# Reordering the closing steps of a two-stage recurrent recommender kernel

### Which function is being tuned?

```python
def gru_step(h, x):                       # first recurrence, over t
    gi = x @ gru_W_ih.T + gru_b_ih
    gh = h @ gru_W_hh.T + gru_b_hh
    r = sigmoid(i_r + h_r); z = sigmoid(i_z + h_z)
    n = tanh(i_n + r * h_n)
    h_new = (1 - z) * n + z * h
...
unit = concatenate([hs, cand_t, hs - cand_t, hs * cand_t])
a = prelu(unit @ att_W1 + att_b1); a = prelu(a @ att_W2 + att_b2)
att = sigmoid(a @ att_W3 + att_b3)        # one score per row and step
def aug_step(h, (x, s)):                  # second recurrence, over hs
    cat = concatenate([x, h])
    r = sigmoid(cat @ aug_Wr + aug_br); u = sigmoid(cat @ aug_Wu + aug_bu)
    h_hat = tanh(concatenate([r * h, x]) @ aug_Wh + aug_bh)
    u = s * u
    h_new = (1 - u) * h + u * h_hat
z1 = prelu(bn(concatenate([u_e, c_e, h_final]) @ dnn_W1 + dnn_b1))
z2 = prelu(bn(z1 @ dnn_W2 + dnn_b2))
return z2 @ dnn_W3 + dnn_b3
```

### What was edited?

The last steady step (T - 1) keeps its update gate in PSUM like the others. In the closing steps TensorE does the reset products of both halves before the update products of both halves; the x parts of the next step are issued within the step before it; the attention products and the update gate's x part of step T come after its reset products. The bias, candidate and user terms of the dense layer move from T + 1 to T + 2, T + 3 and T + 4. ScalarE and VectorE do the attention's operations after those of the recurrence.

```diff
@@ -235,7 +235,7 @@
 
         def homed(i, k):
 
-            return exists(i, k) and not (isinstance(i, int) and RING * i + k == T - 1)
+            return exists(i, k)
 
         def pieces(gru):
 
@@ -570,17 +570,17 @@
                 if t == T:
                     act.wait_ge(fix_turned, 2)
                     nc.scalar.activation(user_t[:], ps_x[:], ACT.Copy).then_inc(fix_copied, 1)
-                if scores_later(i, k):
-                    make_score(group(i, k - 2))
                 for p, (cols, reset, _) in enumerate(pieces(False)):
                     act.wait_ge(ar_done, later(s, p))
                     nc.scalar.activation(ar[:, cols], reset[:, cols], ACT.Sigmoid, bias=col(AUG_R)).then_inc(ar_ready, 1)
                 aug_update(i, k)
-                if ends_group(i, k - 1):
-                    negative_parts(group(i, k - 1))
                 for p, (cols, _, source) in enumerate(pieces(False)):
                     act.wait_ge(ah_done, aug_count(s, p))
                     nc.scalar.activation(hhat[:, cols], source[:, cols], ACT.Tanh, bias=col(AUG_H)).then_inc(hhat_ready, 1)
+                if ends_group(i, k - 1):
+                    negative_parts(group(i, k - 1))
+                if scores_later(i, k):
+                    make_score(group(i, k - 2))
 
             def step(i, k):
                 if exists(i, k):
@@ -925,20 +925,20 @@
                 halves = tuple(enumerate(cols for cols, _, _ in pieces(False)))
                 if RING * i + k == T + 1:
                     scale_rest()
+                for p, cols in halves:
+                    aug_reset_term(i, k, cols, p, ar)
                 if ends_group(i, k - 1):
                     first_sum(group(i, k - 1))
                     first_output(group(i, k - 1))
-                for p, cols in halves:
-                    aug_reset_term(i, k, cols, p, ar)
                 scale(i, k)
                 for p, cols in halves:
                     aug_keep(i, k, cols)
-                if ends_group(i, k - 1):
-                    second_output(group(i, k - 1))
                 for p, cols in halves:
                     aug_take(i, k, cols, p)
                 for p, cols in halves:
                     aug_state(i, k, cols, p)
+                if ends_group(i, k - 1):
+                    second_output(group(i, k - 1))
 
             def step(i, k):
                 if exists(i, k):
@@ -1260,52 +1260,77 @@
                 if exists(i, k + 1):
                     update_input(i, k + 1)
 
+            def closing_reset_input(i, k):
+
+                s = RING * i + k - LAG
+                if s == WHOLE:
+                    pe.wait_ge(h_ready, T)
+                    pe.wait_ge(rh_ready, later(s - 1))
+                else:
+                    pe.wait_ge(ar_ready, later(s - 1))
+                for cols, reset, _ in pieces(False):
+                    exact(reset, W_ARX, h_hi[:, (k - LAG) % RING, :], h_lo[:, (k - LAG) % RING, :], True, False, cols)
+
+            def closing_update_input(i, k):
+
+                s = RING * i + k - LAG
+                pe.wait_ge(ah_ready if s == WHOLE else au_ready, s)
+                exact(ps_au, W_AUX, h_hi[:, (k - LAG) % RING, :], h_lo[:, (k - LAG) % RING, :], True, False)
+
+            def closing_new_input(i, k):
+
+                pe.wait_ge(hhat_ready, aug_count(RING * i + k - LAG - 1))
+                for cols, _, candidate in pieces(False):
+                    exact(candidate, W_AHX, h_hi[:, (k - LAG) % RING, :], h_lo[:, (k - LAG) % RING, :], True, False, cols)
+
+            def dnn_part(weight, moving, start=False):
+
+                for cols, ps in ((LEFT, ps_r), (RIGHT, ps_x)):
+                    mm(ps[:, cols], weight, moving[:, cols], start=start, stop=False)
+
             def closing_step(i, k):
 
                 t = RING * i + k
                 s = t - LAG
                 halves = pieces(False)
                 old = ah[:, (k - LAG - 1) % 2, :]
-                state_hi, state_lo = h_hi[:, (k - LAG) % RING, :], h_lo[:, (k - LAG) % RING, :]
-                if t == T + 1:
-
-                    pe.wait_ge(fix_copied, 2)
-                    pe.wait_ge(dnn_loaded, 48)
-                    pe.wait_ge(constants_set, 2)
-                    for cols, ps in ((LEFT, ps_r), (RIGHT, ps_x)):
-                        mm(ps[:, cols], bias_rows[:, 0:P], ones[:, cols], start=True, stop=False)
-                        mm(ps[:, cols], w[:, W_DU, :], user_t[:, cols], start=False, stop=False)
-                        mm(ps[:, cols], w[:, W_DC, :], cand_t[:, cols], start=False, stop=False)
-                pe.wait_ge(au_ready, s)
-                exact(ps_au, W_AUX, state_hi, state_lo, True, False)
-                if scores_later(i, k):
-                    attention_3(i, k - 2)
-                pe.wait_ge(hhat_ready, WHOLE)
                 if t == T:
-
                     pe.wait_ge(fix_gathered[0], 16 * NC)
+                    pe.wait_ge(hhat_ready, WHOLE)
                     turn(fix_rows[:, 0], ps_x, fix_turned)
-                    pe.wait_ge(h_ready, T)
-                    pe.wait_ge(rh_ready, later(WHOLE - 1))
-                pe.wait_ge(ar_ready, later(s - 1))
-                for cols, reset, _ in halves:
-                    exact(reset, W_ARX, state_hi, state_lo, True, False, cols)
-                if ends_group(i, k - 1):
+                    closing_reset_input(i, k)
                     attention_states(i, k - 1)
-                    attention_products(i, k - 1)
+                    closing_new_input(i, k)
                 for p, (cols, reset, _) in enumerate(halves):
                     pe.wait_ge(ah_ready, aug_count(s - 1, p))
                     mm(reset[:, cols], w[:, W_ARH, :], old[:, cols], start=False, stop=True).then_inc(ar_done, 1)
+                if t == T:
+                    attention_products(i, k - 1)
+                    closing_update_input(i, k)
+                for p, (cols, _, _) in enumerate(halves):
                     last = mm(ps_au[:, cols], w[:, W_AUH, :], old[:, cols], start=False, stop=p == 1)
                 last.then_inc(au_done, 1)
-                pe.wait_ge(hhat_ready, aug_count(s - 1))
-                for cols, _, candidate in halves:
-                    exact(candidate, W_AHX, state_hi, state_lo, True, False, cols)
+                if scores_later(i, k):
+                    attention_3(i, k - 2)
+                if s + 1 < T:
+                    closing_reset_input(i, k + 1)
                 for p, (cols, _, candidate) in enumerate(halves):
                     pe.wait_ge(rh_ready, later(s, p))
                     mm(candidate[:, cols], w[:, W_AHH, :], rh[:, cols], start=False, stop=True).then_inc(ah_done, 1)
                 if ends_group(i, k - 1):
                     attention_2(i, k - 1)
+                if s + 1 < T:
+                    closing_update_input(i, k + 1)
+                    closing_new_input(i, k + 1)
+                if t == T + 2:
+                    pe.wait_ge(fix_copied, 2)
+                    pe.wait_ge(dnn_loaded, 48)
+                    pe.wait_ge(constants_set, 2)
+                    dnn_part(bias_rows[:, 0:P], ones, True)
+                if t == T + 3:
+                    dnn_part(w[:, W_DC, :], cand_t)
+                if t == T + 4:
+                    dnn_part(w[:, W_DU, :], user_t)
 
             def step(i, k):
                 if exists(i, k):
```

### What does the profiler show before the change?

How to read it: one execution, slowest core, us unless ns; L and a number is a source line. 1 busy time by engine, 2 the same in 40 slices (tenths; PEclk the granted TensorE clock), 3 DMA queues, 4 the chain that set the end, 5 groups by cost and what they waited for, 6 DMA issues and landing times.

```text
span 530.1 us, 7231 instructions
## 1 busy us (share of the span) xinstructions
PE 510.6 (96%) x2129; PEld 347.5 (66%) x2129; DVE 465.7 (88%) x775; ACT 310.7 (59%) x503; POOL 319.2 (60%) x311
## 2 busy tenths in 40 slices
PE   3899999999999999999999999999999999999987
PEld 1454766766766766766766767767766767756674
DVE  5479899899999998998998998998998998998565
ACT  1455666666666566566656656665656656664453
POOL 6777776775775775776676666666766763511000
PEclk9999999999999999999999999999999999999999
DMA  5423773763853743753744655655436535302100
GB/s 119 52 56 46 168 137 68 158 103 64 167 96 77 167 84 96 139 88 111 121 95 124 114 79 136 108 95 135 93 90 145 90 86 130 40 2 80 41 0 1
DMA packets 126625, 50.36 MB, mean 95 GB/s; under 512 B 94678, under 2 KB 116567, under 8 KB 126604
## 3 DMA queue, kind: packets, MB, share of 16 engines
q1 hardware_dynamic: 119948, 36.47, 30.0%
q0 software_dynamic: 6656, 13.64, 17.2%
HBM read 38.97 MB, written 11.12 MB: 94 GB/s over the span
## 4 chain that ended last, share of the span: by engine, by line
PE 83%; DVE 8%; ACT 3%; issue 3%; DMA 2%; POOL 1%; DVEq 0%; ACTq 0%
PE ps_x L1082 6%; PE ps_z L992 4%; PE ps_z L994 4%; PE ps_z L993 4%; PE ps_au L993 4%; PE ps_au L992 4%; PE ps_au L994 4%; PE ps_a L1061 3%; PE ps_a L1058 2%; PE ps_nx L992 2%; PE ps_a L992 2%; PE ps_att L1104 2%; PE ps_att L1089 2%; PE ps_att L1100 2%; PE ps_r L992 2%
## 5 line engine op out<-in xcount | busy, mean ns | idle before, releaser
L353 POOL DMA_INDIRECT rows<-recent_emb,idx_now x152 | 148.8, 979 | 35.1 <-issue 27.6
L368 POOL TENSOR_TENSOR x_lo<-x_t,x_hi 128x512 fp32r<-128x512 f32 x42 | 54.4, 1294 | 71.8 <-ACT x_hi L427 71.8
L376 POOL TENSOR_TENSOR hc<-h,cand_t 128x512 f32<-128x512 f32 x44 | 57.7, 1311 | 39.3 <-DVE h_lo L756 38.0
L353 POOL DMA_INDIRECT rows<-recent_emb,idx_all x48 | 47.5, 990 | 15.9 <-issue 13.6
L453 ACT ACTIVATE ah_hi<-ah 128x512 fp32r<-128x512 f32 x44 | 27.8, 633 | 48.6 <-DVE ah L795 48.5
L432 ACT ACTIVATE r<-ps_r,bias_r 128x512 f32<-128x512 f32 x50 | 34.4, 688 | 34.6 <-PE ps_r L1034 29.4
L756 DVE TENSOR_TENSOR h_lo<-h,h_hi 128x512 fp32r<-128x512 f32 x50 | 35.0, 701 | 13.5 <-ACT h_hi L448 13.5
L448 ACT ACTIVATE h_hi<-h 128x512 fp32r<-128x512 f32 x50 | 31.5, 630 | 25.3 <-DVE h L749 24.4
L1082 PE MATMUL ps_x<-rh,w 128*128 128x512 f32 x88 | 44.9, 591 | 0.0
L443 ACT ACTIVATE n<-n_pre,sm 128x512 f32<-128x512 f32 x50 | 36.0, 720 | 12.2 <-DVE n_pre L725 12.2
L469 ACT ACTIVATE hhat<-ps_x,sm 128x512 f32<-128x512 f32 x44 | 30.3, 688 | 15.8 <-PE ps_x L1082 15.8
(11 more groups left out here) (254 smaller groups left out, 1420.4 us busy)
## 6 DMA issues: line engine op xcount, KB each, us to landing
score_all<-score_dram SPq DMA_DIRECT2D x50, 256.0 KB, 3.9
x_dram<-rows SPq DMA_DIRECT2D x42, 256.0 KB
x_square<-x_dram SPq DMA_DIRECT2D x168, 64.0 KB, 2.4
rows<-recent_emb,idx_now POOLq DMA_INDIRECT x152, 3.6
rows<-recent_emb,idx_all POOLq DMA_INDIRECT x48, 3.4
w<-weights SPq DMA_DIRECT2D x1, 512.0 KB, 4.1
w<-weights SPq DMA_DIRECT2D x1, 256.0 KB, 3.9
score_dram<-score SPq DMA_DIRECT2D x13, 8.0 KB
```

What stands on the lines that cost most here:

```text
L353: nc.gpsimd.indirect_dma_start(rows[:, k % RING, c, :], None, recent_emb, bass.IndirectOffsetOnAxis(ap=indices[:, c:c + 1], axis=0))\
L368: nc.gpsimd.tensor_tensor(x_lo[:, k % 2, :], x_t[:, k % 2, :], x_hi[:, k % 2, :].bitcast(fp32), ALU.subtract).then_inc(x_lo_ready, 1)
L376: nc.gpsimd.tensor_tensor(hc[:, k % G, :], h[:, k % RING, :], cand_t[:], ALU.mult).then_inc(hc_ready, 1)
```

### How long did it take before?

| | |
|---|---|
| median of 3 runs | 534.36 us (534.31 to 534.7) |
| profiled execution, its own time | 532.02 us |
| its span in the trace | 530.1 us |
| TensorE matmul busy | 510.6 us (96%) |
| VectorE busy | 465.7 us (88%) |
| ScalarE busy | 310.7 us (59%) |
| GpSimd busy | 319.2 us (60%) |
| granted clock, mean | 0.999 |

### What was predicted before the run?

The closing steps were taken as bound by the second recurrence's loop over TensorE, ScalarE and VectorE. The terms -0.85 - 3.1 + 0.6 + 0.85 + 0.5 sum to -2.0 us, so 532.3 us, range 530.5 to 533.7.

### What happened to the run time?

The edit hardly moved the run time (-0.3%).

| | before | after |
|---|---|---|
| median, 10 runs each | 533.97 us (532.05 to 534.7) | 532.50 us (530.14 to 532.77) |
| ratio | | 0.997, 95% interval 0.9956 to 0.9984 |
| profiled execution, its own time | 532.02 us | 532.64 us |
| its span | 530.1 us | 530.8 us |

A forecast was written before the change was run, and what follows sets the result against it.

The forecast's parts named there:

- the gate's return to PSUM: Last steady step: keep, 1.66 us with its gate from SBUF against 0.68 from PSUM, loses about 1 us; 0.85 is left.
- step T would shorten by 3.1 us, to 7.1: Step T, 10.18 us before: with dense terms, attention and x parts moved, it takes 7.1 us, a gain of 3.1.
- Its update gate also came later than said: Step T: its update gate comes about 0.4 us later, behind the attention products and an x part.
- T + 1 would pay 0.6 us: Step T + 1: the last attention product stands before the candidate's on TensorE, a loss of 0.6 us.
- the dense terms would lengthen T + 2 by 0.85 and T + 3 by 0.5 us: T + 2 and T + 3: the late candidate x part and dense terms behind it lose 0.85 and 0.5 us.
- pairing the halves: Plain steps: gains nothing, as the update gate still waits for four state products and VectorE's chain is the same.
- The way to the slower side: Closing steps: slow keep and dense, attention and late x parts paid in full eat 4 us, ending at 535.6; slower: 0.05.

### Why was the prediction right, and where its terms were off?

The main cause of the measured gain is that step T, the first step in which only the second recurrence is left, fell from 10.18 to 7.46 us in the traces. Before the change two things held it up together. On TensorE the dense layer's bias, user and candidate terms stood ahead of the next state product; with them put back there alone, the step took 10.83 us and the stretch from the last steady step's update gate to the end 51.31 us instead of 47.99 (about 1 us of that is a slower dense part at a fallen clock). On ScalarE and VectorE the attention's operations stood ahead of the candidate and of its share in the new state; with two of them, its negative parts and its second output, put back there alone, the step took 9.44 us and the stretch 50.06. Before the change that stretch took 49.53 us: either one put back costs more than the net gain of 1.54 us, so the change needed both.

Point by point, against the prediction of 532.3 us from terms that sum to -2.0:

- That the last steady step would gain by the gate's return to PSUM, 0.85 us: right in mechanism, too large. It brought 0.61. The operation keep, which forms (1 - u) * h, fell from 1.66 to 0.69 us, and with the gate in SBUF alone put back it was 1.66 us again and the stretch 0.60 longer. The rest of the 0.97 is hidden behind TensorE, whose attention product with the states and candidate x parts ended after the state was ready; step T then starts without a wait for the state.
- That step T would shorten by 3.1 us, to 7.1: right in mechanism, mis-sized by 0.36. It took 7.46 us, with TensorE busy all through, so TensorE's own work set its length. The prediction gave no sum for the 7.1, so which piece of that work it took too short stays open. Its update gate also came later than said: the sigmoid started 3.82 us into the step against 2.03 before, and 1.18 us later than before when counted from the last steady step's gate, where the prediction had 0.4. That cost nothing, as TensorE's work ended after the state was ready.
- What the prediction left out: the update gate's x part of step T used to run while TensorE waited for the last steady step's candidate. Now TensorE stands idle for 0.87 us there, and the x part takes 0.81 us inside step T, since with the gate in PSUM the code lets it wait until that gate has been used. So the gate's return to PSUM may have cost in step T about what it gained ahead of it; no run tested that.
- That T + 1 would pay 0.6 us for the attention product ahead of the candidate's: 0.72 measured. The trace agrees with the cause: ScalarE waited 1.60 us for the candidate's product, against 0.45 in T + 2. No run moved that attention product alone.
- That the dense terms would lengthen T + 2 by 0.85 and T + 3 by 0.5 us: 0.68 and 0.44 measured. With the dense terms left out both steps fell to 5.36 and 5.37 us, so the cost is theirs; the x part, which waits for the candidate just the same, costs nothing alone.
- That pairing the halves gains nothing in a plain step: right as far as a plain step is left to compare. Without the dense terms, steps in the new order took 5.36 and 5.37 us, as in the old one.
- The way to the slower side, a keep that stays slow and terms paid in full in every step, did not come: keep was fast, and T + 4 cost nothing.

The terms as measured sum to -1.54 us in the traces, and the medians differ by 1.47. That 532.3 came so close to the 532.50 us measured is partly luck: the prediction started from 534.36, the median of three runs, where ten runs gave 533.97, and this made up for most of a gain forecast about 0.5 us too large. The traces' own spans, 530.1 and 530.8 us, hide this, as the profiled execution after waited 1.58 us for an input DMA in the opening, where nothing was changed, and reached the last steady step 2.24 us later.

### What carries over to other kernels?

Work that is needed only later (here the dense layer's early terms) belongs where its engine waits anyway, not ahead of a product that the recurrence waits for: in the last closing step the user term cost nothing. In steps where TensorE has only about 0.3 us of slack (5.1 us busy of 5.36 without these terms) part of it is paid again, 0.68 of 1.05 us and 0.44 of 0.86 us here. When two engines hold up a step together, moving the work of one brings little until the other's is moved too: with only TensorE's work moved that step took 9.44 us, with only the attention's 10.83, with both 7.46, against 10.18 before. And compare traces from the first changed instruction on, not by their spans: the opening alone differed by more than the change was worth.

### What did the hardware show that was not expected?

**A VectorE operation with both inputs in SBUF and a GpSimd product got in each other's way.** With both inputs of keep in SBUF (the gate times the score, and the state), keep took 1.66 us while GpSimd made hc, a product for the attention, and hc took 1.67 us instead of 1.28; with the gate in PSUM they took 0.69 and 1.28 us while keep ran wholly within hc. In the closing steps, where GpSimd is idle, the half-width keep from SBUF takes 0.42 us, and a full-width product of two SBUF inputs 0.69. The Trainium skill, "SBUF — State Buffer", section "Who interferes with whom", states that a VectorE instruction with two SBUF inputs contends with a GpSimd instruction that reads SBUF, calls the port pair that they share an exclusive lock, and says that the issue order decides who blocks. The traces agree: in the changed kernel with the last steady step's gate put back in SBUF, hc is issued at 482.64 while VectorE's product of gate and score, which also has two SBUF inputs, runs until 483.16, hc ends at 484.31, and keep, started at 483.20, ends at 484.86, 0.55 us after hc.

**Work on TensorE in the last closing step was worth its time in these traces.** Without any of the dense layer's early terms, and so without the user term in that step, TensorE's granted clock fell to 0.64 on average over the next 4.4 us, between full speed (2.4 GHz) and half of it (1.2 GHz), and the dense layers took 12.88 us; with that term alone they took 11.97 at a clock of 1.00. What went before the fall were idle spells of 0.69 and 0.78 us on TensorE, busy for 3.90 us of the step's 5.37; with the user term it was busy for 4.73 of 5.38. The Trainium skill, "TensorE: Matmul & The Clock Gate", section "What's actually happening", says that the gate is set by how busy TensorE has lately been; the two traces agree with that, and do not settle how often it would happen. So a product that is taken off TensorE there can be paid back as slower products right behind it: 0.9 us here.
